# A matmul against a block diagonal in three rounded passes, its operand built through DRAM

## The diff under test

S is made of three rounded passes (high x high, high x rest, rest x high). For x0, ScalarE rounds a step's rows, GpSimd makes their rests, SyncE's queue spreads both to the blocks of two diagonals in DRAM (cleared once, at the start), and GpSimd's queue reads the whole diagonals back, 128 x 960 each, into one buffer for each part. For x2, ScalarE rounds it behind chunk 4, GpSimd makes the rests; x2 itself is made behind chunk 2 instead of 3, S behind chunk 9 instead of 8. For the last tile VectorE makes the rests.

```diff
-AT_FOLD, AT_X2 = 2, 3
-AT_S = 8
+AT_FOLD, AT_X2 = 2, 2
+AT_X2_HIGH = 4
+AT_S = 9
...
             def diag(s):                                  # SyncE
-                sp.wait_ge(rows_copied, tile_parts(s))
+                sp.wait_ge(rows_lo_ready, s + 1)
-                wait(sp, s_made, (s - 1) * GROUPS)
+                wait(sp, diag_loaded, s * 2 * 16)
-                for b in samples:
-                    rows = slice(b * DIM, (b + 1) * DIM)
-                    sp.dma_start(x0_diag[rows, par, :, b * FCOLS:(b + 1) * FCOLS],
-                                 x0_rows[rows, par, :, :]).then_inc(diag_loaded[par], 16)
+                tiles = tiles_of(s)
+                for part, to in zip((rows_hi, rows_lo), diag_scratch):
+                    blocks = bass.AP(tensor=to.tensor, offset=0,
+                                     ap=[[DIM * DIAG + FCOLS, SPT], [DIAG, DIM],
+                                         [SPT * FCOLS, tiles], [1, FCOLS]])
+                    sp.dma_start(blocks, part[:, 0:tiles, :].bitcast(f32)).then_inc(diag_written, 16)
...
+            def rest_of_rows(s, par):                      # GpSimd
+                tiles = tiles_of(s)
+                gp.wait_ge(rows_hi_ready, s + 1)
+                nc.gpsimd.tensor_tensor(rows_lo[:, 0:tiles, :], x0_rows[:, par, 0:tiles, :],
+                                        rows_hi[:, 0:tiles, :], ALU.subtract).then_inc(
+                                            rows_lo_ready, 1)
+            def rest_of_x2(n, tp):
+                gp.wait_ge(x2_hi_ready, n + 1)
+                nc.gpsimd.tensor_tensor(x2_lo[:, tp, :], x2[:, tp, :], x2_hi[:, tp, :],
+                                        ALU.subtract).then_inc(x2_lo_ready, 1)
+            def load_diag(s):
+                wait(gp, s_made, s * GROUPS)
+                gp.wait_ge(diag_written, (s + 1) * 2 * 16)
+                for part, kept in zip((diag_hi, diag_lo), diag_scratch):
+                    nc.gpsimd.dma_start(part[:, :, :].rearrange("p t w -> p (t w)"), kept).then_inc(
+                        diag_loaded, 16)
...
                         if not is_first(s) or t > 0:
                             add(s, par, t, c)
+                        first = is_first(s)
+                        if i == 0 and (t or not first):
+                            rest_of_x2(s * GROUPS + t - 1, (par * GROUPS + t + 1) % 2)
+                        if first and t == 0 and i == 0:
+                            rest_of_rows(0, 0)
+                        if has(s, 1) and i == 0 and t == (GROUPS - 1 if first else 0):
+                            rest_of_rows(s + 1, 1 - par)
+                        if first and t == 1 and i == 0 or not first and t == 0 and i == 1:
+                            load_diag(s)
...
+            def round_rows(s, par):                        # ScalarE, behind chunk 3 of a step
+                nc.scalar.activation(rows_hi[:, 0:tiles, :], x0_rows[:, par, 0:tiles, :],
+                                     ACT.Copy).then_inc(rows_hi_ready, 1)
+            def round_x2(n, tp):                           # behind chunk 4 of each tile
+                act.wait_ge(x2_ready, n + 1)
+                wait(act, s_made, n - 1)
+                nc.scalar.activation(x2_hi[:, tp, :], x2[:, tp, :], ACT.Copy).then_inc(
+                    x2_hi_ready, 1)
...
             def make_s(s, par, pair, t):                   # TensorE
-                pe.wait_ge(x2_ready, n + 1)
-                pe.wait_ge(diag_loaded[par], (pair + 1) * SPT * 16)
+                pe.wait_ge(x2_lo_ready, n + 1)
+                pe.wait_ge(diag_loaded, (s + 1) * 2 * 16)
                 wait(pe, s_copied, n)
-                mm(s_ps[:, 0:SPT * FCOLS], x2[:, tp, :], x0_diag[:, par, t, :],
-                   start=True, stop=True).then_inc(s_made, 1)
+                to = s_ps[:, 0:SPT * FCOLS]
+                mm(to, x2_hi[:, tp, :], diag_hi[:, t, :], start=True, stop=False)
+                mm(to, x2_hi[:, tp, :], diag_lo[:, t, :], start=False, stop=False)
+                mm(to, x2_lo[:, tp, :], diag_hi[:, t, :], start=False, stop=True).then_inc(s_made, 1)
```

More of the change, by code:

```diff
@@ L91 @@
 AT_ROWS_FIRST = 16
+AT_ROWS_ROUNDED_FIRST = 9
 AT_MULTIPLY_FIRST = [18, 20, 21, 22, 24, 25, 26]
@@ L136 @@
 TAKEN_FROM = 3
-FIRST_DIAG = 3
 GATHERS_AT = [(4, 5), (6,), (7,), (0,), (1, 2), (3,)]
@@ L144 @@
 ]
-AT_FOLD, AT_X2 = 2, 3
-AT_S = 8
+AT_FOLD, AT_X2 = 2, 2
+AT_X2_HIGH = 4
+AT_S = 9
+DIAG = GROUPS * SPT * FCOLS
 FIRST_S_AT = {25: 0, 28: 1}
@@ L198, in program @@
         x0_rows = sb("x0_rows", [P, 2, GROUPS, FCOLS], f32)
-        x0_diag = sb("x0_diag", [P, 2, GROUPS, SPT * FCOLS], f32)
+        rows_hi = sb("rows_hi", [P, GROUPS, FCOLS], f32r)
+        rows_lo = sb("rows_lo", [P, GROUPS, FCOLS], f32r)
+        diag_hi = sb("diag_hi", [P, GROUPS, SPT * FCOLS], f32r)
+        diag_lo = sb("diag_lo", [P, GROUPS, SPT * FCOLS], f32r)
         x1_hi = sb("x1_hi", [P, 2, GROUPS * P], f32r)
@@ L205, in program @@
         x2 = sb("x2", [P, 2, CROSS], f32)
+        x2_hi = sb("x2_hi", [P, 2, CROSS], f32r)
+        x2_lo = sb("x2_lo", [P, 2, CROSS], f32r)
         r0 = sb("r0", [P, BATCH], f32)
-        y_row = sb("y_row", [P, BATCH], f32)
         with ExitStack() as until_rounded:
@@ L222, in program @@
         first_rep = S_flat[0:GF, 17 * BATCH:17 * BATCH + P]
+        zeros = S_flat[:, 20 * BATCH:20 * BATCH + DIAG]
         pairs_flat = pairs[:, :, :].rearrange("p i w -> p (i w)")
@@ L242, in program @@
         LAYER_FIELDS = 2 * cols + 2
-        y_sb = y_row[0:1, :]
+        y_sb = prod[0:1, HIDDEN1 // P, :]
         y_ps = [ps(f"y_ps{i}") for i in range(Y_BANKS)]
@@ L253, in program @@
                    for i in range(2)]
+        diag_scratch = [nc.dram_tensor(f"diag_scratch_{part}", [P, DIAG], f32).ap()
+                        for part in ("hi", "lo")]
         first_ids_loaded, ids_loaded = sem("first_ids_loaded"), sem("ids_loaded")
@@ L276, in program @@
         x0_first_loaded = sem("x0_first_loaded")
-        diag_cleared = sem("diag_cleared")
-        diag_loaded = [sem("diag_loaded0"), sem("diag_loaded1")]
+        zeros_set, diag_cleared = sem("zeros_set"), sem("diag_cleared")
+        rows_hi_ready, rows_lo_ready = sem("rows_hi_ready"), sem("rows_lo_ready")
+        diag_written, diag_loaded = sem("diag_written"), sem("diag_loaded")
         g_op = sem("g_op")
@@ L296, in program @@
         x2_ready = sem("x2_ready")
+        x2_hi_ready, x2_lo_ready = sem("x2_hi_ready"), sem("x2_lo_ready")
         s_made = sem("s_made")
@@ L438, in to_scratch_and_back, with diag @@
                 back(s, par, pair)
-            def diag(s, par, pair, samples=range(SPT)):
-                sp.wait_ge(rows_copied, tile_parts(s))
+            def diag(s):
+                sp.wait_ge(rows_lo_ready, s + 1)
                 sp.sem_inc(sp_waits_over, 1)
-                wait(sp, s_made, (s - 1) * GROUPS)
+                wait(sp, diag_loaded, s * 2 * 16)
                 sp.sem_inc(sp_waits_over, 1)
-                for b in samples:
-                    rows = slice(b * DIM, (b + 1) * DIM)
-                    sp.dma_start(x0_diag[rows, par, :, b * FCOLS:(b + 1) * FCOLS],
-                                 x0_rows[rows, par, :, :]).then_inc(diag_loaded[par], 16)
-            sp.wait_ge(diag_cleared, 1)
+                tiles = tiles_of(s)
[4 more added lines that the diff above has]
+                    sp.dma_start(blocks, part[:, 0:tiles, :].bitcast(f32)).then_inc(diag_written, 16)
+            sp.wait_ge(zeros_set, 1)
+            sp.wait_ge(first_done[GROUPS - 1], (SPT - FIRST_PARTS[GROUPS - 1]) * 16)
+            for to in diag_scratch:
+                sp.dma_start(to, zeros).then_inc(diag_cleared, 16)
             to_scratch(1, 1, 0)
-            diag(0, 0, 0, range(FIRST_DIAG))
+            sp.wait_ge(diag_cleared, 2 * 16)
+            diag(0)
             back(1, 1, 0)
-            diag(0, 0, 0, range(FIRST_DIAG, SPT))
-            diag(1, 1, 0)
+            diag(1)
             to_scratch_and_back(2, 0, 1)
-            diag(2, 0, 1)
+            diag(2)
             to_scratch_and_back(3, 1, 1)
@@ L462, in _ @@
             with sp.Fori(2, STEPS // 2) as k:
-                diag(k * 2 - 1, 1, k - 1)
+                diag(k * 2 - 1)
                 to_scratch_and_back(k * 2, 0, k)
-                diag(k * 2, 0, k)
+                diag(k * 2)
                 to_scratch_and_back(k * 2 + 1, 1, k)
-            diag(STEPS - 1, 1, STEPS // 2 - 1)
+            diag(STEPS - 1)
             sp.wait_ge(y_for_scalar, TILES * PRODUCTS)
@@ L512, in add @@
                                         prod[:, SLOT[c], 0:width], ALU.add).then_inc(g_op, 1)
+            def rest_of_rows(s, par):
[10 more added lines that the diff above has]
+                wait(gp, s_made, s * GROUPS)
+                gp.sem_inc(waits_over, 1)
+                gp.wait_ge(diag_written, (s + 1) * 2 * 16)
+                gp.sem_inc(waits_over, 1)
```

(26 more changed lines are left out.)

## What the kernel has to compute

```python
for W in (f0, f1, f2):
    z = einsum('bfd,bgd->bfgd', x0, xk).reshape(b, f * g, d)
    xk = einsum('bpd,pm->bmd', z, W)      # x1, x2, x3
    outs.append(xk)
result = sum(concatenate(outs, axis=1), axis=-1)   # sums over d
```

## The kernel as it stood

| | before |
|---|---|
| time, median of 3 (lowest to highest) | 646.36 us (646.17 to 647.09) |
| the profiled execution's time, its span | 646.51 us, 644.7 us |
| PE (TensorE) busy | 631.3 us, 98% |
| DVE (VectorE) busy | 560.6 us, 87% |
| ACT (ScalarE) busy | 548.0 us, 85% |
| POOL (GpSimd) busy | 370.2 us, 57% |
| S matmul (line 1008) | 128 instructions, 45.1 us busy, 434 ns each |
| S copied out of PSUM (line 600) | 64, 29.2 us busy, 456 ns each |
| PE's share of the chain that ended last; of it, S | 89%; 5% |

### Profiler output for the unedited kernel

How to read it: one execution, slowest core, us unless ns; L and a number is a source line. 1 busy time by engine, 2 the same in 40 slices (tenths; PEclk the granted TensorE clock), 3 DMA queues, 4 the chain that set the end, 5 groups by cost and what they waited for, 6 DMA issues and landing times.

```text
span 644.7 us, 13355 instructions
## 1 busy us (share of the span) xinstructions
PE 631.3 (98%) x2671; PEld 485.6 (75%) x2671; DVE 560.6 (87%) x1431; ACT 548.0 (85%) x1912; POOL 370.2 (57%) x330
## 2 busy tenths in 40 slices
PE   7899989999999999999999999999999999999998
PEld 6767767777777777777777777777777777787675
DVE  4987999988989889898899988989889889898993
ACT  3768878898998989989899898998989989899882
POOL 6865857565666656666567665666655666333002
PEclk9999999999999999999999999999999999999999
DMA  6132252123021220212302123032130221300300
GB/s 195 48 107 94 69 149 95 27 79 97 15 92 31 73 100 12 92 38 66 100 12 92 39 65 99 12 92 67 37 99 11 92 62 44 97 4 15 133 2 0
DMA packets 30508, 42.76 MB, mean 66 GB/s; under 512 B 16966, under 2 KB 25918, under 8 KB 28019
## 3 DMA queue, kind: packets, MB, share of 16 engines
q1 hardware_dynamic: 24725, 41.18, 20.1%
q0 software_dynamic: 5632, 1.35, 2.9%
q10 hardware_dynamic: 130, 0.00, 0.0%
HBM read 39.23 MB, written 1.91 MB: 64 GB/s over the span
## 4 chain that ended last, share of the span: by engine, by line
PE 89%; POOL 3%; ACT 2%; DMA 2%; DVE 1%; issue 1%; SPq 1%; POOLq 0%; DVEq 0%; ACTq 0%
PE y_ps L997 21%; PE y_ps L996 21%; PE y_ps L998 21%; PE x_ps L982 14%; PE s_ps L1008 5%; POOL gathered L501 2%; POOL S L543 1%; ACT prod L621 1%; PE y_ps L1138 1%; PE y_ps L1137 1%; PE y_ps L1136 1%; DMA x_shifted<-x_scratch 1%; DVE acc_v L817 0%; PE y_ps L1143 0%; DMA gathered<-in_table,rows_sb 0%
## 5 line engine op out<-in xcount | busy, mean ns | idle before, releaser
L621 ACT ACTIVATE prod<-y_ps,x_rows 128x128 f32<-128x128 f32 x1216 | 339.7, 396 | 45.7 <-PE y_ps L998 33.2
L996 PE MATMUL y_ps<-w_hi,x_hi 128*128 128x512 f32 (+1 forms) x640 | 308.2, 482 | 0.9 <-ACT x_hi L594 0.7
L511 POOL TENSOR_TENSOR acc_g<-acc_g,prod 128x512 f32<-128x512 f32 x126 | 170.1, 1350 | 170.8 <-ACT prod L621 169.4
L997 PE MATMUL y_ps<-w_lo,x_hi 128*128 128x512 f32 (+1 forms) x640 | 249.6, 390 | 0.0
L998 PE MATMUL y_ps<-w_hi,x_lo 128*128 128x512 f32 (+1 forms) x640 | 249.0, 389 | 0.0
L810 DVE SCALAR_TENSOR_TENSOR acc_v<-y_ps,x_rows,acc_v 128x128 f32<-128x128 f32 x768 | 215.5, 343 | 3.9 <-PE y_ps L998 0.8
L501 POOL DMA_INDIRECT gathered<-in_table,rows_now x152 | 162.3, 1068 | 48.7 <-issue 28.8
L817 DVE TENSOR_TENSOR acc_v<-acc_v,prod 128x512 f32<-128x512 f32 (+1 forms) x192 | 135.7, 707 | 49.7 <-ACT prod L621 49.0
L996 PEld LDWEIGHTS y_ps<-w_hi,x_hi 128*128 128x128 f32 x640 | 120.4, 188 | 43.8 <-ACT x_hi L594 0.9
L997 PEld LDWEIGHTS y_ps<-w_lo,x_hi 128*128 128x128 f32 x640 | 120.7, 189 | 39.7
L998 PEld LDWEIGHTS y_ps<-w_hi,x_lo 128*128 128x128 f32 x640 | 120.2, 188 | 25.6
(11 more groups left out here) (122 smaller groups left out, 347.1 us busy)
## 6 DMA issues: line engine op xcount, KB each, us to landing
x_shifted<-x_scratch SPq DMA_DIRECT2D x20, 1228.5 KB
x_rep<-x_scratch SPq DMA_DIRECT2D x21, 175.5 KB
x_diag<-x_rows SPq DMA_DIRECT2D x176, 7.5 KB
gathered<-in_table,rows_now POOLq DMA_INDIRECT x152, 2.6
S<-in_w SPq DMA_DIRECT2D x9, 256.0 KB, 5.0
w_raw<-in_w SPq DMA_DIRECT2D x1, 1344.0 KB, 7.6
x_scratch<-gathered SPq DMA_DIRECT2D x21, 58.5 KB
w_raw<-in_w SPq DMA_DIRECT2D x1, 960.0 KB, 4.9
```

Of the source, the lines that this page charges most:

```text
L511: nc.gpsimd.tensor_tensor(acc_g[:, tp, 0:width], acc_g[:, tp, 0:width], prod[:, SLOT[c], 0:width], ALU.add).then_inc(g_op, 1)
L621: last = nc.scalar.activation(into[:, i * CROSS:(i + 1) * CROSS], y_bank(c)[:, i * CROSS:(i + 1) * CROSS], ACT.Copy, scale=x0_rows[:, par, ...
L996: mm(y, hi, w1_hi[:, w], start=True, stop=False)
L997: mm(y, hi, w1_lo[:, w], start=False, stop=False)
```

## A guess before measuring

The prediction took TensorE to bound the loop over the 64 tiles, busy 100.00 of 100 us. Its terms, 646.4 - 6.5 + 2 + 0.7, gave some 642.3 us; it predicted 642.2 us, range 638.5 to 648.0.

## Timing with the edit

New time over old: 1.113, so slower.

The changed kernel takes 720.45 us (718.98 to 723.85, 6 runs) against 647.11 us (646.17 to 649.32, 6 runs) of the kernel before: a ratio of 1.113, 95% interval 1.1105 to 1.1155. It is 73 us slower.

A forecast was written before the change was run, and what follows sets the result against it.

The forecast's parts named there:

- The sum's terms: Whole kernel: 646.4 - 6.5 (S in rounded passes) + 2 (S waiting for x2's rests) + 0.7 (last tile), some 642.3 us.
- GpSimd has room: Loop: GpSimd, busy 63.14 of 100 us, can take x2's rest ahead of S, a subtraction of some 0.4 us.
- a busy share below 100 is slack: Loop: only TensorE, at 100.00 of 100 us, binds; VectorE at 91.41 and ScalarE raised to some 93 stay below.
- S in three passes: Each tile on TensorE: three rounded passes take 0.45 us against about 0.53 unrounded, saving 5 to 8 us over 64 tiles.
- ScalarE's load: Loop: rounding x2 and, once in three tiles, the rows adds about 0.37 us a tile; some 93 of 100, below TensorE.
- the rival named for slower: Loop: busier ScalarE delays GpSimd, S waits 0.2 us a tile, 13 us against 6.5: about 652 us; slower by over 0.2%: 0.17.
- 1 to 4 us charged: Loop: x2's rest, at about 303.45, and TensorE reaching S, at 303.47, nearly tie; the wait costs 1 to 4 us.
- The transfers: x0 path: eight transfers (5.16 us of issue) become two writes and two reads, landing before their use one tile later.
- 0.7 charged for the last tile: Last tile: two more dependent steps cost about 0.7 us.

## Review

### Why the prediction was wrong

Forecast were 642.2 us, from 638.5 to 648.0, and faster with a chance of 0.70; measured were 720.45, against 647.11 before. (The sum's terms add up to 642.6 and not to the 642.3 given; that changes nothing here.)

- **Main cause.** VectorE's additions and pair products, whose two inputs lie in SBUF, and GpSimd's tensor-tensor operations hold each other up when they meet: where the two overlap, one of them often takes longer, and in the changed kernel it is mostly VectorE's (60 of 81 meetings in 300 us, 23 of 72 before). These meetings lengthen VectorE's work by 2.2 us in a tile (0.36 before), VectorE rose to 98 of 100 us and took over as the limit, and a tile went from 8.90 to 10.00 us: some 58 of the 77 us by which the profiled execution is longer. With GpSimd's additions cut from 512 to 8 columns, everything else of the change kept, no lengthened operation of VectorE was left, a tile took 8.80 us and the kernel 649.71 us.
- **The step that failed: "GpSimd has room".** It was read from GpSimd's busy share (63 of 100 us), and the new subtraction was priced only by whether it would end before S needs it. Its price lies in the meetings with VectorE: a subtraction of that size that no other engine waits for, put on GpSimd in the kernel before, cost 34 us, and VectorE's additions of 512 columns went from 687 to 930 ns. With the rests of x2 moved to VectorE the changed kernel took 685.88 us, 35 less, though VectorE had more to do.
- **The trigger that was not looked at: x2's place.** The prediction didn't price making x2 behind chunk 2 in place of 3, as it adds no work. That constant alone, in the kernel before, cost 34 us (682.56): VectorE's order against GpSimd's additions shifts, and they meet. The kernel before with S moved alone took 647.7 us. The two triggers are not simply added: alone they cost 34 us each, in the changed kernel 58 in the loop. The changed kernel with x2 back in its old place was not run, and by which steps the earlier x2 shifts the two engines against each other was not taken apart.
- **That a busy share below 100 is slack.** VectorE stood at 91.41 of 100 us, and by the order that the kernel had, meetings lengthened its work by only 0.36 us a tile. The prediction treated the 9% as spare, and for work that is added it raised ScalarE's share alone.
- **S in three passes: right, and its size right.** Forecast were 0.08 to 0.12 us a tile; with GpSimd's additions cut to 8 columns a tile took 8.80 us against 8.90, 0.10 less.
- **ScalarE's load: right.** Forecast at some 93 of 100 us and harmless; it was 91.76 in the kernel with short additions on GpSimd, and a copy of x2's size added for each tile to the kernel before took 645.81 us.
- **S waiting for x2's rests: the rival named for slower.** It was there and small: TensorE's idle time ahead of S, ended by that subtraction, is 7.4 us in sum over 16 tiles, against 1 to 4 us charged and the 13 us of the rival. With GpSimd's additions cut to 8 columns there is none of it, so the wait came with the meetings. It wasn't the way to slower.
- **The transfers.** That the diagonals' "landing should still precede its use one tile later" held in the loop: with the diagonals read once only, a tile still took 10.04 us. It failed at the end. There is one buffer for each part of the diagonal, so the last read can't start before the 63rd S is made (660.61 to 661.31 us); GpSimd issues it at 661.97, and the last S, with no further tile of products ahead of it, waits until it has landed at 670.49. TensorE waited 6.69 us, against 0.7 charged for the last tile. Behind this wait the granted clock fell, to 0.53 from 670 to 680 us (1.00 before the change in all work behind the last S), and the rest of the kernel took 3.7 us longer; with the diagonals read once both were gone.
- **The start**, 9.5 us up to the fourth S, was not foreseen. In the trace SyncE issues the write of the next x0 to DRAM at 52.36 us instead of 45.64, behind its writes of the diagonals, which come once GpSimd's rests of the rows are done (50.84). The load that brings this x0 back, shifted, is issued at 56.11 us instead of 51.22, and VectorE waits 3.36 us for it. TensorE stands idle for 3.31 us, and its granted clock is 0.51 from 65 to 70 us and 0.81 from 70 to 75 (1.00 before). With the diagonals read once, but still written, 9.2 us of this stayed. With GpSimd's additions cut that write of x0 was issued at 48.98 us, the granted clock stayed at 1.00, and 2.4 us were left. How the 9.5 us divide among queue, meetings and clock was not isolated.

The Trainium skill states the rule: in "SBUF — State Buffer", section "Who interferes with whom", a DVE instruction with two SBUF inputs contends with a GpSimd instruction that reads SBUF, while one with at most one SBUF input, outside the two-port modes, does not. By that rule, the trace agrees: the 60 VectorE operations of 200 to 500 us in the changed kernel that took over 0.1 us longer than usual all have two SBUF inputs and a GpSimd tensor-tensor operation beside them, and the products that read PSUM keep 341 ns.

### What to carry to other kernels

Before work is put on an engine with idle time, list which of its neighbour's operations it can stop, and price the new operation on the neighbour as well: here, VectorE operations with two SBUF inputs against GpSimd's tensor-tensor operations. A kernel whose engines are near full may be fast only because such operations mostly miss each other; here a move of one operation in the order, with no work added, cost 5%. To see it, compare the mean of unchanged operations between the two traces first: where the same line takes longer, look in the timeline at what runs beside it.

### What the runs showed of the hardware

- A VectorE addition that by its record began 0.5 us ahead of GpSimd's still ended behind it: 366.33 to 368.69 against 366.83 to 368.12. Begun first, by the record, does not mean let through first. Where VectorE's record began just ahead of GpSimd's, it could go the other way, and GpSimd's addition took 1.81 us instead of 1.28:

```profile
214.45 0.68 DVE L885 TENSOR_TENSOR acc_v<-acc_v,prod 128x512 f32<-128x512 f32 x1
214.47 1.81 POOL L528 TENSOR_TENSOR acc_g<-acc_g,prod 128x512 f32<-128x512 f32 x1 [1.15 <-ACT prod L682]
```

- GpSimd's indirect gathers, about 1 us each, left VectorE's additions at their length: of 33 additions of 512 columns that began during one in the kernel before (100 to 540 us), the longest took 0.69 us.
- GpSimd's other operations stretch too: from 200 to 400 us the subtraction of 128 columns took 696 ns on average in the changed kernel, and 450 ns where its additions were short.
